# A fused cross-attention, self-attention and FFN kernel: query weights streamed during attention, a later set of tiles projected beside it, softmax weighting moved to VectorE

### What does this kernel compute?

```python
x = x + softmax(layernorm(x) @ ctx^T) @ ctx            # per batch: 32 queries, 257 keys, 2048 channels
y = layernorm(x)
q = einsum('bsD,Ddh->bsdh', y, Wq) + bq                # Wq: 2048 x 64 x 32, 16.8 MB
k, v = y @ Wk + bk, y @ Wv + bv                        # one head: 64 wide
p = softmax(q^T-by-k outer product * 64**-0.5, over e)   # scores[b,s,d,e] = sum_h q[b,s,d,h] * k[b,s,e]
o = einsum('bsde,bse->bsd', p, v)
x = x + broadcast(o over the 32 heads)
w = weight_q3 / 7 * (hi - lo) + lo                     # groups of 32, 2048 x 2048
x = x + layernorm(x) @ w^T + bias
```

### Which lines change?

Three things change. (1) The Wq pieces go to three staging places outside the key buffers (`prod`, the xn2T half of `turned`, the head of `qkv`), three pieces in attention tile 1 and two in each of tiles 2 to 8; the keys of tile 1 are loaded at once. (2) The tiles projected inside attention are 8 to 13 instead of 0 to 5, each in the attention tile that follows it; the FFN's tile order begins with them. (3) The multiplication by v moves from GpSimd to VectorE, so that the three VectorE steps of a quarter stand together, and the schedule of the quarters is new: 16 in attention tiles 10 to 15 (three each in 10 to 13, two each in 14 and 15), 48 in FFN tiles 2 to 13 (four each). In an attention tile the second quarter is now summed ahead of `least(t)`, which frees the softmax of the scores; before, only the denominator of the first one was.

```diff
+W_AT = {1: (0, 1, 2), **{t: (2 * t - 1, 2 * t) for t in range(2, 9)}}
+SELF_PERIODS = {10: (0, 1, 2), 11: (3, 4, 5), 12: (6, 7, 8), 13: (9, 10, 11), 14: (12, 13), 15: (14, 15)}
+SELF_TILES = {i: tuple(range(16 + NS * (i - 2), 16 + NS * (i - 1))) for i in range(2, 14)}
-EARLY = tuple(range(6))
+EARLY = tuple(range(8, 14))
-        w_stage = [arena[:, 4 * SLOT + n * D:4 * SLOT + (n + 1) * D] for n in range(4)]
+        w_stage = [prod[:], turned[:, D:2 * D], qkv[:].rearrange("p t n -> p (t n)")[:, 0:D]]
 # SyncE: load_w(c) waits w_summed for c >= 3 (three stages); start:
-            for c in range(W_CHUNKS):
-                load_w(c)
-            sp.wait_ge(w_summed, W_CHUNKS)
             load_keys(1, 0)
             load_keys(1, 1)
             load_x(2)
 # SyncE, attention tile t, after the keys, store_x1(t - 1), the wait for that store, load_x(t + 2):
+                for c in W_AT.get(t, ()):
+                    load_w(c)
-                if t == 1:
+                if t == 7:
                     sp.dma_start(rng_of, ranges).then_inc(rng_loaded, 16)
+                    # ... the loads of Wk, Wv, bk, bv, which stood before load_w
 # ScalarE, attention tile t:
                     if j == 2:
                         for u in own[:1]:
                             exp_slice(u)
+                    elif j == 3:
+                        for u in own[1:2]:
+                            exp_slice(u)
                 exp_scores(t)
...
-                for u in own[1:]:
+                for u in own[2:]:
                     exp_slice(u)
 # VectorE:
+            def sum_unit(u):
+                m, s = u // NS, u % NS
+                S = prod_slot[u % 2]
+                dve.wait_ge(exp_ready, u + 1)
+                if s == 0 and m >= 1:
+                    dve.wait_ge(o_ready, m)
+                nc.vector.tensor_reduce(den[:, s * DS:(s + 1) * DS], S, AX.X, ALU.add).then_inc(den_ready, 1)
+                dve.wait_ge(den_ready, u + 1)
+                nc.vector.scalar_tensor_tensor(S, S, 1.0, qkv[:, ORDER[m], 2 * DH:3 * DH].unsqueeze(1)
+                                               .broadcast_to((P, DS, DH)), ALU.mult, ALU.mult).then_inc(weighted_ready, 1)
+                dve.wait_ge(weighted_ready, u + 1)
+                nc.vector.tensor_reduce(num[:, s * DS:(s + 1) * DS], S, AX.X, ALU.add).then_inc(num_ready, 1)
+                if s == NS - 1:
+                    finish_self(m)
 # VectorE, attention tile t:
-                for u in SELF_PERIODS.get(t - 1, ()):
-                    sum_weighted(u)
...
+                    for c in W_AT.get(t - 1, ()):
+                        sum_heads(c)
                     for u in own[:1]:
-                        sum_probs(u)
+                        sum_unit(u)
...
                     if t - 1 in EARLY:
                         qkv_out(t - 1)
                     if t + 1 < NT:
                         normalise1(t + 1)
+                for u in own[1:2]:
+                    sum_unit(u)
...
                 least(t)
                 finish_probs(t)
                 empty_probs(t)
-                for u in own[1:]:
-                    sum_probs(u)
+                for u in own[2:]:
+                    sum_unit(u)
 # VectorE, FFN tile i:
+                for d in range(1, DB):
+                    for u in own[d - 1:d]:
+                        sum_unit(u)
+                    add_residual(i, d, i * DB + d)
+                for u in own[DB - 1:]:
+                    sum_unit(u)
 # GpSimd: weigh(u) is gone; products stand alone
```

More of the change, by code:

```diff
@@ L41 @@
 NBANK = 3
-SELF_PERIODS = {t: (2 * (t - 2), 2 * (t - 2) + 1) for t in range(2, 14)}
-SELF_CUTS = tuple(24 + 10 * (n // 3) + 3 * (n % 3) for n in range(13))
-SELF_TILES = {i: tuple(range(SELF_CUTS[i - 2], SELF_CUTS[i - 1])) for i in range(2, 14)}
+W_AT = {1: (0, 1, 2), **{t: (2 * t - 1, 2 * t) for t in range(2, 9)}}
+SELF_PERIODS = {10: (0, 1, 2), 11: (3, 4, 5), 12: (6, 7, 8), 13: (9, 10, 11), 14: (12, 13), 15: (14, 15)}
+SELF_TILES = {i: tuple(range(16 + NS * (i - 2), 16 + NS * (i - 1))) for i in range(2, 14)}
 BY_PE = 3 * TPB
@@ L245, in build @@
         keys_loaded = [sem(f"keys_loaded{n}") for n in range(SLOTS)]
-        w_loaded = [sem(f"w_loaded{n}") for n in range(4)]
+        w_loaded = [sem(f"w_loaded{n}") for n in range(3)]
         small_loaded = sem("small_loaded")
@@ L364, in load_w @@
             def load_w(c):
-                if c >= 4:
-                    sp.wait_ge(w_summed, c - 3)
+                if c >= 3:
+                    sp.wait_ge(w_summed, c - 2)
                 if c < DC:
@@ L370, in load_w @@
                     source = bq.rearrange("d h -> (d h)").unsqueeze(0).broadcast_to((P, D))
-                sp.dma_start(w_stage[c % 4], source).then_inc(w_loaded[c % 4], 16)
+                sp.dma_start(w_stage[c % 3], source).then_inc(w_loaded[c % 3], 16)
             def load_later(n):
@@ L473, in _ @@
                     load_x(t + 2)
-                if t == 1:
+                for c in W_AT.get(t, ()):
+                    load_w(c)
+                if t == 7:
                     sp.dma_start(rng_of, ranges).then_inc(rng_loaded, 16)
+                    sp.dma_start(w_proj[:, :, DH:2 * DH], Wk.rearrange("(c p) d o -> p c (d o)", p=P)
+                                 ).then_inc(small_loaded, 16)
+                    sp.dma_start(w_proj[:, :, 2 * DH:3 * DH], Wv.rearrange("(c p) d o -> p c (d o)", p=P)
+                                 ).then_inc(small_loaded, 16)
+                    sp.dma_start(bias_qkv[:, DH:2 * DH], bk.rearrange("d o -> o d").broadcast_to((P, DH))
+                                 ).then_inc(small_loaded, 16)
+                    sp.dma_start(bias_qkv[:, 2 * DH:3 * DH], bv.rearrange("d o -> o d").broadcast_to((P, DH))
+                                 ).then_inc(small_loaded, 16)
             load_later(0)
@@ L766, in token_high @@
                 if i == 0:
-                    act.wait_ge(num_ready, 24)
+                    act.wait_ge(num_ready, 16)
                 elif i == 1:
@@ L826, in _ @@
                     if j == XN2_GROUP and t - 1 in EARLY:
+                        if t - 1 == EARLY[0]:
+                            act.wait_ge(w_summed, W_CHUNKS)
                         empty_tokens("xn2", t - 1, xn2T)
@@ L910, in sum_heads @@
             def sum_heads(c):
-                dve.wait_ge(w_loaded[c % 4], 16 * (c // 4 + 1))
+                dve.wait_ge(w_loaded[c % 3], 16 * (c // 3 + 1))
                 target = w_proj[:, c, 0:DH] if c < DC else bias_qkv[:, 0:DH]
-                nc.vector.tensor_reduce(target, w_stage[c % 4].rearrange("p (d h) -> p d h", h=H), AX.X,
+                nc.vector.tensor_reduce(target, w_stage[c % 3].rearrange("p (d h) -> p d h", h=H), AX.X,
                                         ALU.add).then_inc(w_summed, 1)
@@ L969, in find_top @@
                                                ALU.max).then_inc(top_ready, 1)
-            def sum_probs(u):
+            def sum_unit(u):
+                m, s = u // NS, u % NS
+                S = prod_slot[u % 2]
                 dve.wait_ge(exp_ready, u + 1)
-                m, s = u // NS, u % NS
                 if s == 0 and m >= 1:
                     dve.wait_ge(o_ready, m)
[L976 to L980, removed]
+                nc.vector.tensor_reduce(den[:, s * DS:(s + 1) * DS], S, AX.X, ALU.add).then_inc(den_ready, 1)
+                dve.wait_ge(den_ready, u + 1)
+                nc.vector.scalar_tensor_tensor(S, S, 1.0, qkv[:, ORDER[m], 2 * DH:3 * DH].unsqueeze(1)
+                                               .broadcast_to((P, DS, DH)), ALU.mult, ALU.mult).then_inc(weighted_ready, 1)
                 dve.wait_ge(weighted_ready, u + 1)
[L982 to L985, removed]
+                nc.vector.tensor_reduce(num[:, s * DS:(s + 1) * DS], S, AX.X, ALU.add).then_inc(num_ready, 1)
                 if s == NS - 1:
@@ L1057, in _ @@
                     add_weighed(t - 1)
-                if t == 1:
-                    for c in range(4, W_CHUNKS):
-                        sum_heads(c)
-                for u in SELF_PERIODS.get(t - 1, ()):
-                    sum_weighted(u)
-                if own and own[0] % NS == 0:
-                    find_top(own[0] // NS)
+                for u in own:
+                    if u % NS == 0:
+                        find_top(u // NS)
                 if t >= 1:
@@ L1069, in _ @@
                         stats1(t + 1)
+                    for c in W_AT.get(t - 1, ()):
+                        sum_heads(c)
                     for u in own[:1]:
-                        sum_probs(u)
-                    if t == 1:
+                        sum_unit(u)
+                    if t == EARLY[0] + 1:
                         dve.wait_ge(small_loaded, 64)
@@ L1085, in _ @@
                 empty_probs(t)
-                for u in own[1:]:
-                    sum_probs(u)
-                if t == 0:
-                    for c in range(4):
```

(18 more changed lines are left out.)

### What does the profiler show before the change?

The page is one execution under the profiler, slowest core; times in us unless marked ns, Lnnn a source line. Parts: engine busy times, 40 slices in busy tenths (PEclk is TensorE's granted clock), DMA queues, the critical chain, the costliest instruction groups (busy, mean ns, idle before and its releaser), DMA issues.

```text
span 1444.2 us, 23059 instructions
## 1 busy us (share of the span) xinstructions
PE 1344.6 (93%) x9648; PEld 799.4 (55%) x9648; DVE 719.6 (50%) x893; ACT 526.3 (36%) x941; POOL 707.1 (49%) x539
## 2 busy tenths in 40 slices
PE   6339999999998999999998999999999999999998
PEld 5126777766665666666994434444444444444443
DVE  1851355454545454529676535555545546645411
ACT  5024655655665666655652112111111111111100
POOL 1000344443453545206544438878768777876600
PEclk9759999999999999999999999999999999999999
DMA  9887777776887888867933652322212222222120
GB/s 323 356 339 279 267 293 277 260 257 242 301 287 294 306 303 303 307 257 283 318 117 88 176 152 59 80 88 88 88 59 88 61 57 88 88 88 80 38 59 29
DMA packets 175480, 271.57 MB, mean 188 GB/s; under 512 B 95761, under 2 KB 95761, under 8 KB 161681
## 3 DMA queue, kind: packets, MB, share of 16 engines
q1 hardware_dynamic: 174224, 261.71, 52.1%
q10 hardware_dynamic: 1152, 8.39, 1.5%
HBM read 215.55 MB, written 33.55 MB: 172 GB/s over the span
## 4 chain that ended last, share of the span: by engine, by line
PE 75%; SPq 10%; DMA 8%; DVE 4%; ACT 2%; issue 1%; POOL 0%; DVEq 0%; ACTq 0%; POOLq 0%
PE pv L647 15%; PE pv L649 15%; PE bank L648 12%; PE bank L527 9%; SPq L356 7%; PE pv L622 6%; DMA klast<-ctx 4%; PE sums L648 4%; PE pv L527 4%; PE pv L599 4%; PE sums L577 3%; PE sums L599 2%; DVE wqkv L913 1%; PE pv L618 1%; DMA arena<-x_scratch 1%
## 5 line engine op out<-in xcount | busy, mean ns | idle before, releaser
L647 PE MATMUL pv<-arena,turned 128*128 128x512 f16 x1024 | 389.1, 380 | 4.1 <-issue 3.5
L649 PE MATMUL pv<-arena,turned 128*128 128x512 f16 x1024 | 388.9, 380 | 0.0
L648 PE MATMUL bank<-arena,turned 128*128 128x512 f16 x768 | 291.7, 380 | 0.0
L1201 POOL TENSOR_TENSOR prod<-prod,qkv 128x1024 f32<-128x1024 f32 x64 | 158.3, 2473 | 204.9 <-DVE den L976 204.9
L711 ACT COPY arena<-bank 128x512 f32<-128x512 f32 x382 | 198.3, 631 | 147.4 <-PE bank L527 146.8
L527 PE MATMUL bank<-ident,arena 128*128 128x128 f32 x1528 | 194.6, 282 | 45.2 <-DMA arena<-ctx 45.1
L527 PEld LDWEIGHTS bank<-ident,arena 128*128 128x128 f32 x1528 | 169.4, 143 | 70.4 <-DMA arena<-ctx 45.3
L740 ACT ACTIVATE prod<-prod 128x1024 f32<-128x1024 f32 x64 | 69.9, 1091 | 362.2 <-POOL prod L1194 362.2
L976 DVE TENSOR_REDUCE den<-prod 128x16 f32<-128x1024 f32 x64 | 77.4, 1209 | 194.4 <-ACT prod L740 193.8
L647 PEld LDWEIGHTS pv<-arena,turned 128*128 128x128 f16 x1024 | 100.4, 98 | 126.1 <-issue 6.0
L649 PEld LDWEIGHTS pv<-arena,turned 128*128 128x128 f16 x1024 | 100.4, 98 | 121.5 <-issue 1.3
(11 more groups left out here) (109 smaller groups left out, 1607.3 us busy)
## 6 DMA issues: line engine op xcount, KB each, us to landing
arena<-ctx SPq DMA_DIRECT2D x256, 512.0 KB, 10.9
x_buf<-x SPq DMA_DIRECT2D x16, 1024.0 KB, 4.8
arena<-L_attn_Wq SPq DMA_DIRECT2D x16, 1024.0 KB, 7.5
x_scratch<-x_buf SPq DMA_DIRECT2D x16, 1024.0 KB, 12.6
x_buf<-x_scratch SPq DMA_DIRECT2D x16, 1024.0 KB, 4.7
out<-x_buf SPq DMA_DIRECT2D x16, 1024.0 KB, 3.8
arena<-x_scratch ACTq DMA_DIRECT2D x8, 1024.0 KB, 6.7
x_buf<-L_ffn_weight_q SPq DMA_DIRECT2D x6, 1024.0 KB, 4.9
```

The costliest lines, as they stand in the source:

```text
L647: nc.tensor.matmul(high, x_high[p][:, c, :], w_high[d][:, c, :], start=(c == 0), stop=False)
L648: nc.tensor.matmul(low, x_high[p][:, c, :], w_low[d][:, c, :], start=(c == 0), stop=(c == DC - 1))
L649: mm = nc.tensor.matmul(high, x_low[p][:, c, :], w_high[d][:, c, :], start=False, stop=(c == DC - 1))
L1201: nc.gpsimd.tensor_tensor(S, S, qkv[:, ORDER[m], 2 * DH:3 * DH].unsqueeze(1).broadcast_to((P, DS, DH)), ALU.mult).then_inc(weighted_ready, 1)
```

### How fast was the old version?

| what | value |
|---|---|
| time, median of 3 runs | 1446.16 us (1445.8 to 1448.21) |
| profiled execution | 1445.92 us, span 1444.2 us, mean granted clock 0.977 |
| busy in the span: PE, DVE, ACT, POOL | 1344.6, 719.6, 526.3, 707.1 us |
| 40 to 60 us: PE busy, clock, DMA share, GB/s | 10.04 us, 0.85, 0.91, 383 |
| 60 to 80 us: the same | 0.00 us, 0.50, 0.94, 374 |
| 80 to 100 us: the same | 3.73 us, 0.50, 0.77, 292 |
| 300 to 400 us: the same | 97.73 us, 1.00, 0.78, 282 |
| 500 to 560 us: the same | 56.72 us, 1.00, 0.79, 288 |
| 900 to 1000 us (FFN): PE, DVE, ACT, POOL busy | 100.00, 57.51, 21.20, 76.59 us |

### What was predicted before the run?

The prediction took TensorE to bound the kernel nearly everywhere, except for one wait for keys. Its terms were 1446 - 47 (wait removed) + 10 (DMA queue) + 14 (VectorE) = 1423, taken as 1422 us, range 1404 to 1437.

### Faster or slower?

Run time went up by 1.4%.

| kernel | median us | runs | ratio to the kernel before (95% interval) |
|---|---|---|---|
| before | 1447.16 | 1445.8 to 1448.21 | |
| changed | 1467.88 | 1464.23 to 1470.15 | 1.0141 (1.0117 to 1.0166) |

The prediction was 1422 us (1404 to 1437), faster. The change made the kernel slower.

The account below looks back on a forecast made before the run.

Parts of the forecast that it names:

- The hole: TensorE's 45.1 us wait for the keys of attention tile 1; removing it, with half-clock time around it, gains 47 us.
- The DMA queue: Attention tiles 1 to 8: two Wq blocks need 5.8 us against about 4 free; late keys cost 10 us in all.
- VectorE in tiles 10 to 15: Attention: two quarters ahead of the least score cost 2 us each in tiles 10 to 14, some 6 in tile 15.
- Nothing moves in the FFN: FFN: GpSimd loses 2.47 us a quarter, VectorE gains it; both stay under TensorE's 41 us a tile, no change.
- strongest way to slower: FFN loop on VectorE overruns by 2 us a tile over 12 tiles, attention gives back 35: 1458 us; slower 0.04.
- The sum: Whole kernel: 1446 - 47 + 10 + 14 = 1423, taken as 1422 us.

### Why was the prediction wrong?

The main cause of the slower time is where VectorE does the self-attention quarters (a quarter is 16 x 64 of a token's 64 x 64 outer product), not the loads that the change moved. Each quarter is now three VectorE steps (sum, multiplication by v, sum), and in attention tiles 10 to 15 the second one was put ahead of the least score, on which the softmax and TensorE's next turns wait. These six tiles took 279.3 us, 37.5 more than such tiles took before. With that one quarter moved behind the probabilities, all work kept, the kernel fell from 1467.88 to 1441.69 us, 0.5% under the kernel before (ratio 0.9954, 0.9931 to 0.9977). The rest is a ring of waits in the FFN (some 12 to 16 us) and tiles 1 to 9, mostly the DMA queue (19 us). Against these 72.3 us stood a gain of 48.1 us.

Point by point:

- **The hole is worth 47 us: right.** The prediction read it as one wait of TensorE for keys of 45.1 us with the clock at 0.50 around it. With each tile counted at what its kind took before, it measured 48.1 us.
- **The DMA queue costs 10 us: too small by half, and not for the reason given alone.** Tiles 1 to 9 lost 19.1 us. The prediction priced two Wq pieces of 5.8 us against 4 us of slack. It left out the loads of Wk, Wv and the ranges in tile 7, which come behind the same pieces. The keys of tile 8 were issued at 315.19 us, behind them; TensorE then waited 5.3 us for keys, and tile 8 took 46.6 us. With 14 of the 17 Wq loads left out tiles 1 to 9 fell by 14.2 us and the kernel to 1458.42 us; two slow tiles, 3 and 4 (39.5 and 37.2 us), stayed slow, so not all of it is the Wq bytes, and the cause of those two stays open. With the small loads spread over five tiles, tile 8 fell to 37.2 us and the total did not move (1467.46 us).
- **VectorE in tiles 10 to 15 costs 14 us: the mechanism right, the size wrong.** This is the step that failed most: 37.5 us. The prediction said 2 us a tile where a projection hides the quarters and 6 us in tile 15; the five projected tiles lost 4.2 to 7.9 us each, and tile 15, 8.4. In tile 12 of the changed kernel VectorE could start at 512.53 us and the scores ended at 519.05: 6.5 us. Into that had to go a first quarter (3.65), the bias add (0.35), the normalising and a second quarter. The prediction had 3.6 us for a quarter and gave the normalising no time in the sum; in the tile that it read the normalising took 1.34 us. They took 4.82 (with the division that closes four quarters) and 2.89. So the least score came 5.0 us after the scores, not some 2. Then the wait cost more than itself: after 5 us idle TensorE's next 32 turns took 5.41 us where 3.97 is usual, with the granted clock at a mean of 0.69 over the 7 us that followed.
- **Nothing moves in the FFN: wrong, by 15.7 us.** Busy times were compared with TensorE's 41.4 us a tile (VectorE is busy some 80% in the changed kernel), and busy time is not what counts. VectorE went round in 43.75 us: fourth residual, last quarter, GpSimd's add of the self-attention output, statistics, normalising and rounding on ScalarE, the split of the tokens into a high and a low f16 part, residuals and quarters. On this lap it stood idle 7.8 us for ScalarE, and GpSimd beside it slowed a 64-column step to 3.54 us and the token split to 5.92. The prediction's strongest way to slower was this loop, put at 40 us and, if it overran, at 2 us a tile over 12 tiles; it overran by 2.3. It cost 16 us and not 28, because VectorE fell behind TensorE first (the fourth residual of tile 8 came 14 us after TensorE had ended the tile, that of tile 2 within 0.5 us): TensorE's tiles stayed at 41.4 to 41.6 us in FFN tiles 2 to 7, and only from tile 8 on did it wait for the split tokens of the next tile and take 43.7 to 44.1 us. The same forecast had attention give back 35 us; it gave back 56.6. With the multiplication left out the lap no longer bound (41.4 us a tile, 1428.98 us in all); with the second quarter moved and the FFN's quarters done one tile ahead it fell to 40.5 us with all work kept, but the two tiles that took six quarters used up the gain (1438.42 us against 1441.69).
- **The sum.** With the second quarter later and the multiplication left out, so that nearly nothing of VectorE's cost is left, the kernel took 1423.54 us, 1.7% under the one before. That kernel leaves out the multiplication by v altogether, so it shows what the cost is and is no version to use. So the streaming of the query weights is a gain of its own, and the quarters' new schedule more than used it up.

### What carries over to other kernels?

When work moves to another engine, don't ask whether that engine has time left over; lay its list beside the step that the bottleneck waits for, and count what now stands ahead of that step between the moment its input is there and the moment it is needed. Filler work belongs behind the step that releases others. For a stage that repeats, add up the whole lap of waits (here from one tile's last residual to the next one's, over three engines) and compare it with the bottleneck's own time: a lap of 43.75 us came to bind a TensorE that needs 41.44 a tile, although no engine but TensorE was full. Such a lap can hide at first: TensorE felt it only from the ninth FFN tile on, when VectorE had fallen behind by 2.3 us in each tile since the third.

### What did the runs show of the hardware?

VectorE steps took very different times as GpSimd worked beside them. In the changed kernel the multiplication by v took 1.22 us with GpSimd idle and 2.56 us beside its products; the normalising of 2048 columns took 2.89 us beside a GpSimd product that started 0.1 us earlier, and 1.34 us in the tile of the kernel before that was read for the prediction, after GpSimd's own step had been held (3.38 us for a weighting whose mean was 2.47). A multiplication of only 64 columns took 3.54 us, started 0.15 us after GpSimd's 3.63 us add, where in the kernel with the quarters ahead it took 0.25 us with GpSimd idle; and the token split took 5.92 us, started 0.3 us after GpSimd's bias add, against a mean of 4.24 us before and 2.28 us in the first tile, where GpSimd ran nothing long. In each the step that began second ended, within 0.3 us, when the first one's time and its own were both spent.

The Trainium skill, page "SBUF — State Buffer", section "Who interferes with whom", says that VectorE and GpSimd share one pair of ports under an exclusive lock, and that a VectorE instruction with two SBUF inputs contends with a GpSimd instruction that reads SBUF. The trace agrees: the multiplication by v and the token split have two such inputs. The 64-column step and the normalising have one; the section names their kind, tensor_scalar, among those that can enter the two-port modes and so take the shared pair, and says that the engine which issues second then blocks fully. The trace agrees: 64 columns stretched to 3.54 us are a lock and not a shared bandwidth. The same section says that a VectorE instruction with at most one SBUF input and outside the two-port modes is free of it; the sums agree, at 1.21 to 1.22 us whatever GpSimd did.

So less GpSimd work did not free VectorE: with its weighting gone, GpSimd's next steps fell on other VectorE steps, the token split among them, whose mean went from 4.24 to 5.70 us.
